# Output projection of an attention: eight chunks from split operands, with the first block one step later

**Profile.** The page is one execution under the profiler, slowest core; times in us unless marked ns, Lnnn a source line. Parts: engine busy times, 40 slices in busy tenths (PEclk is TensorE's granted clock), DMA queues, the critical chain, the costliest instruction groups (busy, mean ns, idle before and its releaser), DMA issues.

```text
span 439.2 us, 5109 instructions; the slowest of 8 cores (437.7 to 439.2 us)
## 1 busy us (share of the span) xinstructions
PE 427.9 (97%) x1974; PEld 313.7 (71%) x1974; DVE 334.6 (76%) x326; ACT 281.0 (64%) x343; POOL 33.2 (8%) x33
## 2 busy tenths in 40 slices
PE   7999999999999999999999999999999999999993
PEld 7777887777777776677776667677777777777772
DVE  2662573999699598989777756579998897987964
ACT  3641434878868983696348647269777767767751
POOL 0000000000000001000146252500000000000000
PEclk9999999999999999999999999999999999999997
DMA  8999605999999999999608254698999999999201
GB/s 224 303 345 332 221 1 183 315 331 333 350 345 344 344 333 337 325 340 346 251 0 287 95 194 147 239 307 287 333 334 332 332 349 348 342 336 332 99 1 37
DMA packets 19512, 116.74 MB, mean 266 GB/s; under 512 B 3428, under 2 KB 4012, under 8 KB 6048
## 3 DMA queue, kind: packets, MB, share of 16 engines
q1 hardware_dynamic: 19378, 116.21, 78.2%
q10 hardware_dynamic: 110, 0.20, 0.1%
HBM read 116.00 MB, written 0.41 MB: 265 GB/s over the span
## 4 chain that ended last, share of the span: by engine, by line
PE 94%; DVE 2%; DMA 2%; ACT 1%; issue 0%; SPq 0%; ACTq 0%; DVEq 0%
PE PS L368 17%; PE PS L369 17%; PE PS L372 17%; PE PS L339 6%; PE PS L341 6%; PE PS L340 6%; PE PS L1266 4%; PE PS L1505 4%; DMA CR<-context_dram 2%; PE PS L1532 2%; PE PS L625 2%; PE PS L1481 1%; PE PS L1488 1%; PE PS L1490 1%; PE PS L1489 1%; PE PS L1367 1%
## 5 line engine op out<-in xcount | busy, mean ns | idle before, releaser
L320 DVE TENSOR_TENSOR LO<-RAW,HI 128x2048 fp32r<-128x2048 f32 x85 | 191.9, 2286 | 13.8 <-ACT HI L313 13.7
L313 ACT ACTIVATE HI<-RAW 128x2048 fp32r<-128x2048 f32 x85 | 162.1, 1914 | 48.5 <-PE PS L372 35.7
L368 PE MATMUL PS<-HI,XH 128*100 128x512 f32 x240 | 95.7, 399 | 0.0
L369 PE MATMUL PS<-HI,XL 128*100 128x512 f32 x240 | 94.6, 394 | 0.0
L372 PE MATMUL PS<-LO,XH 128*100 128x512 f32 x204 | 55.3, 392 | 0.0
L368 PEld LDWEIGHTS PS<-HI,XH 128*100 128x100 f32 x240 | 39.5, 165 | 15.5
L369 PEld LDWEIGHTS PS<-HI,XL 128*100 128x100 f32 x240 | 39.5, 165 | 15.3
L372 PEld LDWEIGHTS PS<-LO,XH 128*100 128x100 f32 x204 | 33.6, 165 | 13.8
L320 DVE TENSOR_TENSOR MORE_LO<-MORE_RAW,HI 128x2048 fp32r<-128x2048 f32 x16 | 37.4, 2340 | 2.0 <-ACT HI L313 2.0
L313 ACT ACTIVATE HI<-MORE_RAW 128x2048 fp32r<-128x2048 f32 x16 | 30.8, 1923 | 9.3 <-PE PS L372 8.3
L528 POOL TENSOR_TENSOR TOTAL<-TOTAL,E 128x400 f32<-128x400 f32 (+2 forms) x19 | 26.9, 1415 | 16.5 <-ACT E L891 15.8
(11 more groups left out here) (189 smaller groups left out, 659.5 us busy)
## 6 DMA issues: line engine op xcount, KB each, us to landing
RAW<-weights_dram SPq DMA_DIRECT2D x89, 1024.0 KB, 10.5
MORE_RAW<-weights_dram SPq DMA_DIRECT2D x16, 1024.0 KB, 9.8
CR<-context_dram SPq DMA_DIRECT2D x7, 361.0 KB, 11.2
RAW<-weights_dram SPq DMA_DIRECT2D x4, 256.0 KB, 7.6
XT<-x_t_dram SPq DMA_DIRECT2D x1, 400.0 KB, 15.7
R<-x_dram SPq DMA_DIRECT2D x1, 400.0 KB
CX<-context_dram SPq DMA_DIRECT2D x1, 328.0 KB, 15.4
DECAY<-decay_dram SPq DMA_DIRECT2D x1, 312.5 KB
```

The source lines that it names most:

```text
L313: act.activation(c.HI[:, hi_slot(chunk), :], raw, ACT.Copy).then_inc(c.w_hi, 1)
L320: dve.tensor_tensor(low, raw, c.HI[:, hi_slot(chunk), :].bitcast(F32), ALU.subtract).then_inc(c.w_lo, 1)
L368: pe.matmul(out, xh(k), wh, start=first and k == 0, stop=False, skip_group_check=True)
L369: pe.matmul(out, xl(k), wh, start=False, stop=False, skip_group_check=True)
```

**Starting point.**

| | before |
|---|---|
| time, median of 3 runs | 441.1 us (440.76 to 441.14) |
| the profiled execution: its own time | 441.01 us |
| its span on the slowest core | 439.2 us (cores: 437.7 to 439.2) |
| granted TensorE clock, mean of each core | 0.994 to 0.998 |
| busy share of the span: TensorE, VectorE, ScalarE, GpSimd | 97%, 76%, 64%, 8% |
| chain of waits that ended last: TensorE | 94% |

**Computes.**

```python
x = layernorm(x + retention(x))
x = layernorm(x + cross_attention(x, context))   # the change is in here
x = layernorm(x + gated_ffn(x))

# cross_attention: 16 query heads, 4 key/value groups, 722 context keys + 100 own keys
probs = softmax(q @ k_full.T * scale + mask)
out = probs @ v_full                    # (100, 2048): four groups of 512 columns
return out @ wo                         # (2048, 1024)
```

**Modification.** No group is plain any more. The first group's two chunks are copied to HI and split like the others, in the first group's own steps, and some of the other copies move by a step. The first block of the projection of the first and second group moves from step 1 to step 2, and step 4 takes two blocks. The last group's first chunk runs its products with the copies first and waits for the low part of the activation (OL) only before the products that read it.

```diff
-PLAIN_GROUPS = (0,)
+PLAIN_GROUPS = ()
 PLAIN = (C_LATE, C_LATE + 1) + tuple(C_AWO + 2 * g + n for g in PLAIN_GROUPS for n in range(2))
...
-OUTPUT_AT = ((0, 0, 1, 2, 3, 4, 5, 6), (0, 0, 1, 2, 3, 4, 5, 6), (0, 0, 0, 0, 1, 2, 2, 2))
-
-HI_AT = ((C_AWO + 2, 1, 1), (C_AWO + 3, 1, 3), (C_AWO + 4, 1, 5), (C_AWO + 5, 2, 1),
-         (C_AWO + 6, 2, 5), (C_AWO + 7, 3, 1))
-
-VECTOR_AT = ((), (2, 5), (2, 5), (2, 5))
+OUTPUT_AT = ((0, 0, 0, 1, 2, 4, 5, 6), (0, 0, 0, 1, 2, 4, 5, 6), (0, 0, 0, 0, 1, 2, 2, 2))
+
+HI_AT = ((C_AWO, 0, 1), (C_AWO + 1, 0, 3), (C_AWO + 2, 1, 1), (C_AWO + 3, 1, 3),
+         (C_AWO + 4, 1, 6), (C_AWO + 5, 2, 1), (C_AWO + 6, 2, 6), (C_AWO + 7, 3, 1))
+
+VECTOR_AT = ((2, 5), (2, 5), (2, 5), (2, 5))
...
-    output_blocks(KV_N - 1, 0, CK)
+    oh = lambda k: c.OH[:, (KV_N - 1) % 2, k * T:(k + 1) * T]
+    ol = lambda k: c.OL[:, (KV_N - 1) % 2, k * T:(k + 1) * T]
+    wait_lo(c, pe, C_FFN - 2)
+    pe.wait_ge(c.oh_made, KV_N - len(PLAIN_GROUPS))
+    for k in range(CK):
+        wh, wl = weight(c, C_FFN - 2, k)
+        pe.matmul(c.PS[0:T, 0, :], oh(k), wh, start=False, stop=False, skip_group_check=True)
+        pe.matmul(c.PS[0:T, 0, :], oh(k), wl, start=False, stop=False, skip_group_check=True)
+    pe.wait_ge(c.ol_made, KV_N - len(PLAIN_GROUPS))
+    for k in range(CK):
+        mm = pe.matmul(c.PS[0:T, 0, :], ol(k), weight(c, C_FFN - 2, k)[0], start=False,
+                       stop=k == CK - 1, skip_group_check=True)
+    mm.then_inc(c.chunk_used, 1)
```

**Estimate beforehand.** The prediction took TensorE to bound the kernel, in the attention and the feed-forward stage behind it. From 441.1 us, 2.8 us of gain and 2.3 us of loss gave 440.6 us, range 439.0 to 442.2 us.

**Effect.** Change in run time: +0.61%.

| | before | changed |
|---|---|---|
| time, median | 441.12 us | 444.08 us |
| ratio to the kernel before, 95% interval | | 1.0061 (1.0047 to 1.0074) |
| span of the profiled execution, slowest core | 439.2 us | 442.6 us |
| spans of the eight cores | 437.7 to 439.2 us | 438.6 to 442.6 us |

The kernel became slower by 0.6%, 2.7 us of 441.

The account below looks back on a forecast made before the run.

Parts of the forecast that it names:

- second low part: First group, VectorE: ahead of the rotation of queries that TensorE transposes next; 2.28 us late, about 0.9 us more lost.
- first low part: First group, VectorE: starts behind a maximum, takes 2.28 us, delays the next maximum TensorE needs; 1.4 us lost.
- wait for OL: TensorE: first block a step later and last group's copy-only products first remove both waits; 1.4 us gained together.
- Cheaper blocks: Attention, TensorE: eight plain fp32 blocks (0.86 us each) become 24 split matmuls (0.69 us per three); 1.4 us gained.
- expected slower case: Second group: VectorE enters late, its low part delays maxima 1.4 us more, 442.0 us; slower by over 0.2%: 0.24.
- ScalarE's room: First group: ScalarE has room for the two added copies; no loss was counted for them.

**Why the prediction was wrong.**

The prediction was 440.6 us, a small gain, from 2.8 us won and 2.3 us lost; measured were 444.1 us, 2.7 us more than before by the ratio. The main cause of the outcome is one that its sum does not hold: the second low part in the first group makes GpSimd late with the running sum of the exponentials, TensorE waits 1.95 us for that sum, and on some cores its clock is granted at half for 3.4 to 6.8 us around and behind the end of the wait.

- **The second low part, put at 0.9 us, is the step that failed.** It was costed by VectorE's queue alone: the rotation of the queries late, so their transposes on TensorE late. That path cost 0.5 us: with GpSimd kept out of it, the transposes began 1.89 us behind the first sum instead of 1.40. The larger cost went through GpSimd, which the sum left out. The low part takes two SBUF operands, as GpSimd's add does. While it and the rotation ran, GpSimd's last two adds of the group took 5.45 us, where before they took 1.04 and 1.22 us. With one operand of the second low part taken from PSUM, the last add took 1.03 us, the wait was gone and the first group, from its first weighted values to its sum, took 12.3 us instead of 14.4, so 2.1 us less. With both low parts of the first group changed in that way it took 11.9 us, and the kernel 440.82 us. With the adds cut to 16 columns it took 11.9 us as well, and the kernel 440.48 us. Of the 3.2 us lost in the first group (14.4 against 11.2), 2.5 us thus came through GpSimd and 0.7 us through VectorE's queue. The Trainium skill's GPSIMD Engine Reference, section "8. Key points", has the rule: GpSimd shares its SBUF interfaces with VectorE, with "contention with DVE instructions in a 2-port perf mode or with two SBUF inputs". These runs agree on the two SBUF inputs: an add took 1.03 us inside a low part with one of them. The profile before could have warned: in the second group, which had a low part at that place already, three adds took 5.78 us beside it, against 1.05 us for one that ran alone. TensorE did not wait for the sum there: the last add of that group ended at 243.72, 4.0 us before the sum began.
- **The clock was not in the sum.** In the three executions of the changed kernel that its ratio rests on, four, three and seven of the eight cores showed a mean clock of 0.992 or less; in the profiled execution of the kernel before none was under 0.994. On the profiled core 0 the stretch behind the wait took 20.3 us instead of 17.9. With the wait filled by 8 small matmuls, and nothing moved, all cores kept their clock and the ratio fell from 1.0061 to 1.0031. About half of the slowdown is the clock, then, and half the first group's waits less what the later groups won.
- **The first low part, put at 1.4 us for a late maximum, was right in its mechanism and nearly so in its size at that place.** Counted from the first weighted values, the product that needs the maximum started 1.2 us later than before (7.63 against 6.40 us). The trace shows 0.95 us of this as a wait, since it counts the wait from the end of the record before, which overlaps with its successor when there is no wait. By the end of the first group part of it was made up: 11.9 against 11.2 us with both low parts freed from GpSimd, 12.3 with the second alone freed.
- **The wait for OL, put at 1.4 us, gave 1.1 us.** OL is the low part of the activation. The first of the two waits was won in full: with the first group left plain, the stretch from the second to the third sum fell from 19.9 to 18.9 us. In the last group the 0.7 us became a wait of 0.2 us for the copy and one of 0.3 us for VectorE's layer norm, and 0.1 us was left.
- **Cheaper blocks, put at 1.4 us, held their price, but VectorE's lateness took 0.9 us of it.** Two of the eight blocks lie behind the second sum and gave 0.36 us there (18.92 to 18.56 us, first group plain against both low parts from PSUM), as 0.17 us a block says. The other six should have given 1.0 us in the second group and 0.15 was left (18.20 to 18.05): by the start times of their weighted values, TensorE had lost 0.5 us there before the second group's first weighted values, at the transposes named above, and 0.5 us at a later maximum.

The expected slower case, VectorE late in the second group for 1.4 us more, existed in that form, but with 0.5 us at the maximum. ScalarE's room was judged rightly: of TensorE's waits in the first group, 2.0 us are for GpSimd's sum and 0.9 us for VectorE's maximum, and none is put down to ScalarE.

**What to carry to other kernels.**

A VectorE operation that reads two tensors from SBUF cost more than its own time here where GpSimd added tensors at the same moment; look at who waits for GpSimd before placing it, or give the operation one PSUM operand. (The runs that did so subtracted a PSUM bank that does not hold the high part, so they show the time and not a usable kernel.) When an idle time like the 1.95 us here opens on a busy TensorE, read the granted clock of every core behind it, since the slowest one makes the time; small matmuls in the wait kept the clock here. A wait with nothing to fill it in one stage can cost more than cheaper matmuls win in all the others.

**What was not expected of the hardware.**

- VectorE and GpSimd held each other up: a rotation product of 0.69 us took 1.53 us beside GpSimd's add, while the low part kept its 2.28 us and GpSimd waited. The wait was not in proportion to the add's size: an add cut to 16 columns, 0.23 us by itself, took 1.87 us when it met the second low part, and ended 0.08 us behind it. The other way round a VectorE step on 100x4 numbers took 0.91 us beside an add of 400 columns and 0.16 us where the adds were cut. With the raw chunk in SBUF and the second operand in PSUM the low part still took 2.28 us, and GpSimd's add took 1.03 us inside it.
- The same wait of 1.95 us, on all eight cores, came with a granted clock of 0.50 on cores 0, 1, 4 and 5 of the profiled execution and of 1.00 on the others. The Trainium skill's "TensorE: Matmul & The Clock Gate", Part 1, has 1.2 GHz as the lower of the two levels, half of 2.4 GHz; the 0.50 agrees. The wait of 0.95 us for the maximum, left alone in the three kernels without the wait for the sum, was followed by 1.00 on all cores of their profiled executions. Single cores with a mean clock of 0.993 turned up now and then in other executions of two of those kernels, one at 0.991 in one execution of the kernel before, and single ones at 0.991 and 0.992 with the wait filled by 18 matmuls; what decides which core falls stays open.
